# A four-layer graph network on one core: source one-hots in halves, and no work on the last batch of edges

### What does this kernel compute?

```python
# layer 0
Wh = h @ W + b
sim = dot(Wh[row], Wh[col]) / max(norm(Wh[row]) * norm(Wh[col]), EPS)
base = adj_v * softplus(deg_coeff[0] * deg_v + deg_coeff[1]) * (row != col)
prop_pos = segment_sum((base * relu(sim))[:, None] * Wh[col], row)
prop_neg = segment_sum((base * -relu(-sim))[:, None] * Wh[col], row)
# layer 1
aggr = segment_sum(relu(x[src] + edge_attr @ We + be), dst)
# layer 2
msg = concat([hn[src], mlp(edge_z)]);  msg_sum = segment_sum(mlp(msg), dst)
# layer 3, six heads
e = einsum('ehf,hf->eh', leaky_relu(gl[src] + gr[dst], 0.2), att)
p = exp(e - segment_max(e, dst)[dst]);  alpha = p / (segment_sum(p, dst)[dst] + 1e-16)
out = segment_sum(alpha[:, :, None] * gl[src], dst)
```

### What was edited?

In `edge0` VectorE writes each one-hot in two instructions, columns 0 to 1535 and 1536 to 3135, and raises its semaphore after each; TensorE waits for the first before chunk 0 and for the second before chunk 3. The last pair of `edge0` has 6 tiles in place of 16. In every other edge stage the second batch of the last pair is left out on every engine; the same guard stands at the head of each body. The scores of that batch, which the softmax reads, are set to zero by one transfer in `setup`. The softmax still runs over all 816 tiles.

```diff
+USED = -(-E // ROWS)
...
+def empty(last, h):
+    return last and h >= USED - (BATCHES - 2)
+
+def tiles_of(t):
+    return min(2 * B, -(-E // P) - t * 2 * B) if isinstance(t, int) else 2 * B
...
+                sp.wait_ge(zero_ready, 1)
+                for n in range(USED, BATCHES):
+                    sp.dma_start(k.scores_d[:, n:n + 1].rearrange("h a b e -> h (a b) e"), zeros[:, :]
+                                 ).then_inc(zero_stored, 16)
...
             self.gather(nc, pool, t, 0, kept)
-            self.gather(nc, pool, t, 1, kept)
+            if not empty(last, 1):
+                self.gather(nc, pool, t, 1, kept)
...
+    SIDES = (0, 1536, NR)
...
-                    for j in range(PB):
+                    for j in range(tiles_of(t)):
                         nc.gpsimd.indirect_dma_start(
...
-                        pe.wait_ge(hot_v, NV * t + BY_DVE.index(j) + 1)
                         hot, used = slot_v(q, j), used_v
                     for i, (o, w) in enumerate(CHUNKS):
+                        if j in BY_DVE and o in SIDES:
+                            pe.wait_ge(hot_v, 2 * (NV * t + BY_DVE.index(j)) + SIDES.index(o) + 1)
                         mm = pe.matmul(acc[:, i, 0:w], ...
...
-                    for j in range(PB):
+                    for j in range(tiles_of(t)):
                         add_up(t, q, j)
...
                     wait_past(dve, used_v, NV * t + BY_DVE.index(j) + 1 - RING_V)
-                    dve.tensor_scalar(slot_v(q, j)[:, :], k.node_row[:, :], col[q][:, j:j + 1],
-                                      mag[q][:, j:j + 1], ALU.is_equal, ALU.mult).then_inc(hot_v, 1)
+                    for a, b in zip(SIDES, SIDES[1:]):
+                        dve.tensor_scalar(slot_v(q, j)[:, a:b], k.node_row[:, a:b], col[q][:, j:j + 1],
+                                          mag[q][:, j:j + 1], ALU.is_equal, ALU.mult).then_inc(hot_v, 1)
 
                 def products(t, q, m):
-                    dve.wait_ge(gathered[q], 16 * PB * (m + 1))
+                    dve.wait_ge(gathered[q], 16 * (PB * m + tiles_of(t)))
...
                     for h in (0, 1):
+                        if empty(last, h):
+                            continue
                         n = 2 * t + h + 1
-                        if not (last and h):
+                        if not empty(last, h + 1):
```

More of the change, by code:

```diff
@@ L163, in setup @@
             "softplus_arg_ready", "softplus_parts_ready", "fold_in_psum", "x_loaded")
+        zero_ready, zero_stored = c.sems("zeros_ready", "zeros_stored")
+        zeros = c.sb("zeros", [H * B, P])
         w2 = c.sb("deg_v", [P, TILES])
@@ L196, in _ @@
                     sp.dma_start(dst, src).then_inc(loaded, 16)
+                sp.wait_ge(zero_ready, 1)
+                for n in range(USED, BATCHES):
+                    sp.dma_start(k.scores_d[:, n:n + 1].rearrange("h a b e -> h (a b) e"), zeros[:, :]
+                                 ).then_inc(zero_stored, 16)
                 sp.wait_ge(loaded, 16 * len(loads))
+                sp.wait_ge(zero_stored, 16 * (BATCHES - USED))
             @block.gpsimd
@@ L226, in _ @@
                 step = Chain(dve, chain_s)
+                dve.memset(zeros[:, :], 0.0).then_inc(zero_ready, 1)
                 dve.memset(k.eps[:, :], 1e-5)
@@ L876, in body @@
                             rows(t + 2, q, a - 1)
-                        one(t, q, a)
+                        if BY_ACT[a] < tiles_of(t):
+                            one(t, q, a)
                     if more(t, 1):
@@ L895, in one @@
                 def one(t, q, j):
+                    if j >= tiles_of(t):
+                        return
                     wait_past(dve, used_v, NV * t + BY_DVE.index(j) + 1 - RING_V)
-                    dve.tensor_scalar(slot_v(q, j)[:, :], k.node_row[:, :], col[q][:, j:j + 1],
-                                      mag[q][:, j:j + 1], ALU.is_equal, ALU.mult).then_inc(hot_v, 1)
+                    for a, b in zip(SIDES, SIDES[1:]):
+                        dve.tensor_scalar(slot_v(q, j)[:, a:b], k.node_row[:, a:b], col[q][:, j:j + 1],
+                                          mag[q][:, j:j + 1], ALU.is_equal, ALU.mult).then_inc(hot_v, 1)
                 def products(t, q, m):
-                    dve.wait_ge(gathered[q], 16 * PB * (m + 1))
+                    dve.wait_ge(gathered[q], 16 * (PB * m + tiles_of(t)))
                     dve.wait_ge(wc_read, 3 * t + 3)
@@ L912, in both_norms @@
                     dve.tensor_tensor(s[:, 1, :], g[q][:, :, D], wcs[q][:, :, D], ALU.mult).then_inc(norms_done, 1)
-                    wait_past(dve, hot_v, NV * (t - 1))
+                    wait_past(dve, hot_v, 2 * NV * (t - 1))
                     wait_past(dve, hot_a, NA * (t - 1))
@@ L1256, in _ @@
                 ends_apart(pe, body)
-                pe.wait_ge(added[B - 1], BATCHES + 1)
-                sum_up(BATCHES, 1)
+                pe.wait_ge(added[B - 1], USED + 1)
+                sum_up(USED, 0)
             @block.scalar
@@ L1344, in _ @@
                 ends_apart(dve, body)
[L1345 to L1348, removed]
+                onehot(dve, k, oh[0][:, :, :], PAIRS - 1, 0, row).then_inc(oh_ready, 1)
+                add(USED - 1, 1, PAIRS - 2)
+                message(USED, 0)
+                add(USED, 0, PAIRS - 1)
 def edge3a(nc, k):
@@ L1407, in _ @@
                 pairs(sp, body)
-                for h in (0, 1):
-                    sp.wait_ge(kept[h], 16 * PAIRS)
+                sp.wait_ge(kept[0], 16 * PAIRS)
+                sp.wait_ge(kept[1], 16 * (PAIRS - 1))
+                sp.wait_ge(ga.idx_loaded[1], 16 * PAIRS)
+                sp.wait_ge(rows_ready[1], 16 * PAIRS)
+                sp.wait_ge(win_ready[1], 16 * B * PAIRS)
             @block.gpsimd
@@ L1462, in _ @@
                 ends_apart(pe, body)
-                turn_scores(BATCHES, 1)
+                turn_scores(USED, 0)
             @block.scalar
@@ L1497, in _ @@
                 body(PAIRS - 1, False, True)
-                store(BATCHES, 1, BATCHES - 1, PAIRS - 1)
-                for h in (0, 1):
-                    act.wait_ge(stored[h], 16 * PAIRS)
+                store(USED, 0, USED - 1, PAIRS - 1)
+                act.wait_ge(stored[0], 16 * PAIRS)
+                act.wait_ge(stored[1], 16 * (PAIRS - 1))
             @block.vector
```

### What does the profiler show before the change?

The page is one execution under the profiler, slowest core; times in us unless marked ns, Lnnn a source line. Parts: engine busy times, 40 slices in busy tenths (PEclk is TensorE's granted clock), DMA queues, the critical chain, the costliest instruction groups (busy, mean ns, idle before and its releaser), DMA issues. The chain is left out here.

```text
span 5746.1 us, 96033 instructions
## 1 busy us (share of the span) xinstructions
PE 4360.2 (76%) x26671; PEld 3148.2 (55%) x26822; DVE 3838.4 (67%) x6491; ACT 2375.9 (41%) x6303; POOL 3841.1 (67%) x3386
## 2 busy tenths in 40 slices
PE   4999999999688888883555656648888787059997
PEld 3454545555466666663455555535545454059996
DVE  5787778777432222325566666658888887889997
ACT  2888998998400000000444444411111111047774
POOL 4888888888377777760777777747777776145554
PEclk7999999999765666655788887769999999579998
DMA  3333333333111111120111111124444444011111
GB/s 88 75 81 79 76 79 81 77 76 74 21 39 39 39 40 39 39 34 3 40 39 39 39 39 39 39 57 133 131 136 132 131 133 115 24 50 48 48 50 32
DMA packets 488838, 369.53 MB, mean 64 GB/s; under 512 B 354912, under 2 KB 377889, under 8 KB 488793
## 3 DMA queue, kind: packets, MB, share of 16 engines
q1 hardware_dynamic: 377891, 269.65, 16.5%
q0 software_dynamic: 104448, 94.21, 9.0%
q10 hardware_dynamic: 6454, 5.13, 0.3%
HBM read 333.06 MB, written 35.55 MB: 64 GB/s over the span
## 5 line engine op out<-in xcount | busy, mean ns | idle before, releaser
L798 POOL DMA_INDIRECT edge_src_rows<-table_wh,edge_gather_idx x816 | 1117.7, 1370 | 262.4 <-issue 260.1
L692 POOL DMA_INDIRECT edge_src_rows<-table_h,edge_gather_idx x816 | 769.8, 943 | 347.5 <-issue 257.9
L692 POOL DMA_INDIRECT edge3a_src_rows<-table_h,edge3a_gather_idx x816 | 769.9, 944 | 317.3 <-issue 254.8
L692 POOL DMA_INDIRECT edge_cat<-table_hn,edge_gather_idx x816 | 783.3, 960 | 278.9 <-issue 257.9
L826 PE MATMUL edge_sums_ps<-edge_onehot_src,edge_halves 128*128 128x512 bf16 (+1 forms) x4181 | 883.0, 359 | 94.3 <-DVE edge_onehot_src L898 88.7
L1060 DVE TENSOR_TENSOR layers_accT<-layers_accT,edge_sums_ps 64x128 f32 (+1 forms) x1632 | 360.6, 280 | 749.6 <-PE edge_sums_ps L1121 708.1
L826 PEld LDWEIGHTS edge_sums_ps<-edge_onehot_src,edge_halves 128*128 128x128 f16 x4284 | 389.5, 100 | 526.7 <-DVE edge_onehot_src L898 94.3
L898 DVE TENSOR_SCALAR edge_onehot_src<-layer_node_row,edge_src_col,edge_magnitude 128x3136 bf16<-128x3136 f16 x612 | 672.0, 1100 | 1.5 <-PE edge_sums_ps L826 1.5
L865 ACT ACTIVATE edge_onehot_src_act<-edge_distance,edge_magnitude,edge_minus_magnitude 128x3136 bf16<-128x3136 f16 x204 | 612.2, 3001 | 10.4
L1438 PE MATMUL edge3a_z_ps<-Wz,edge3a_both_ends_t 128*128 128x396 f32 x1632 | 589.7, 513 | 6.7 <-DVE edge3a_terms L1525 5.5
L860 ACT ACTIVATE edge_distance<-layer_node_row,edge_src_col 128x3136 f16<-128x3136 f16 x204 | 591.9, 2901 | 2.8 <-ACT edge_onehot_src_act L865 0.4
(11 more groups left out here) (293 smaller groups left out, 7803.3 us busy)
## 6 DMA issues: line engine op xcount, KB each, us to landing
edge_dst_row<-in_dst_row SPq DMA_DIRECT2D x102, 512.0 KB
edge3a_dst_row<-in_dst_row SPq DMA_DIRECT2D x102, 512.0 KB
edge_window<-table_wh SPq DMA_DIRECT2D x816, 32.5 KB
edge_edge_attr<-in_ea SPq DMA_DIRECT2D x102, 256.0 KB
edge3a_window<-table_h SPq DMA_DIRECT2D x816, 32.0 KB
kept_rows<-edge3a_src_rows SPq DMA_DIRECT2D x102, 256.0 KB
edge3b_src_rows<-kept_rows SPq DMA_DIRECT2D x102, 256.0 KB
edge_src_rows<-table_wh,edge_gather_idx POOLq DMA_INDIRECT x816
```

The lines of the kernel that those rows point to most:

```text
L692: nc.gpsimd.indirect_dma_start(self.slot(h, j), None, self.table[:, :], bass.IndirectOffsetOnAxis(ap=self.idx[h][:, j:j + 1], axis=0)).the ...
L798: nc.gpsimd.indirect_dma_start(g[q][:, j, :], None, k.t_wh[:, :], bass.IndirectOffsetOnAxis(ap=idx[q][:, j:j + 1], axis=0)).then_inc(gathe ...
```

### How fast was the old version?

| | us |
|---|---|
| median of 3 runs (5750.54 to 5755.24) | 5751.77 |
| profiled execution, its own time | 5747.9 |
| its span | 5746.1 |
| PE busy | 4360.2 (76%) |
| DVE busy | 3838.4 (67%) |
| POOL busy | 3841.1 (67%) |
| ACT busy | 2375.9 (41%) |
| last sums of `edge0` ready | 1501.2 |
| gathers of `edge1`, first to last | 1538.9 to 2567.9 |
| gathers of `edge2`, first to last | 2737.3 to 3779.1 |
| gathers of `edge3a`, first to last | 3837.1 to 4866.4 |

### What happened to the run time?

Run time went down by 3.1%.

The changed kernel takes 5573.55 us (median of 8 runs, 5570.42 to 5577.73) against 5755.38 us for the kernel before in the same comparison (8 runs): ratio 0.9685, 95% interval 0.9674 to 0.9695. That is 182 us less, where 85 us were forecast.

A forecast was written before the change was run, and what follows sets the result against it. GpSimd's gathers were taken to bound the first edge stage at 27.1 us a pair, with TensorE the next limit. Halves 30 us plus padding 55 us gave 85 us: 5752 - 85 = 5667 us, range 5630 to 5712 us.

The forecast's parts named there:

- the halves' term: First edge stage: one-hots written in two halves save 0.6 us a pair, about 30 us.
- GpSimd fills the pair of batches: First edge stage: 816 gathers, busy 1117.7 us with 262.4 us between them, fill about 27.1 us a pair.
- A gather cannot proceed inside a one-hot: First edge stage: gathers take 1370 ns beside one-hots against 944 ns later; two short one-hots give earlier gaps.
- a fifth of the 6.8 us: First edge stage: if a fifth of gather time spent behind VectorE returns, GpSimd saves 1.4 us a pair.
- the halves cannot bring more than 1.7 us a pair: First edge stage: TensorE's 88.7 us wait for one-hots caps the halves' gain at about 1.7 us a pair.
- VectorE has slack for about 1 us of added cost a pair: First edge stage: halves add perhaps 1 us of fixed cost on VectorE, which has slack.
- The padding returns 55 us: All edge stages: leaving out the padding saves 30 + 7 + 18 = 55 us.
- 30 in three stages: Next three edge stages: one empty batch less in each saves 10.1, 10.2 and 10.1 us of gathers.
- 7 in the last: Last edge stage: one empty batch less saves 7 us of ScalarE's work and waits.
- 18 at the end of the first: End of first edge stage: ten tiles fewer save TensorE 14 us, plus 4 us of waiting.
- The 4 us of TensorE's wait for the last products: End of first edge stage: 16 gathers become 6, saving 4 us of TensorE's 5.61 us wait.
- The rival: First edge stage: gathers grow 0.08 us each, 1.3 us a pair, 66 us, giving 5763 us; chance of slower 0.02.

### Why the prediction missed: the mechanism was right, the size of the halves' term was not

The main cause of the measured 182 us is that GpSimd's gathers set the pace of the first stage, and that cutting VectorE's one-hots in two lets them through faster. A gather went from 1370 to 1088 ns, and a pair of batches from 26.88 to 24.82 us. With only the padding left out the kernel took 5692.29 us; with the one-hots cut as well, but TensorE waiting for both parts, 5579.64 us; with TensorE waiting for each part by itself 5573.55 us. The forecast was 85 us, 55 for the padding and 30 for the halves.

- *GpSimd fills the pair of batches, 27.1 us by the gathers' busy and idle time.* Right: the pair took 26.88 us. With whole one-hots and 12 gathers a pair in place of 16, the pair took 24.84 us and the kernel 5589.03 us, 103 us less than with all 16.
- *A gather cannot proceed inside a one-hot, and two short ones give it earlier gaps.* Right as far as the runs show. In the first stage before, the gathers that overlapped a one-hot took 1647 ns, and those beside an idle VectorE 944 ns. Two instructions are not enough by themselves: cut into 3072 and 64 columns, the gather took 1478 ns and the kernel 5778.91 us.
- *If a fifth of the 6.8 us that a pair's gathers spend behind VectorE comes back, 0.6 us reaches the pair: 30 us.* This step failed. The fifth was assumed and came from no row. (1370 - 1088) x 16 = 4.5 us came back, two thirds of the 6.8, and 2.1 us reached the pair. GpSimd no longer fills the pair after that: with 0.30 us between gathers, 16 x (1088 + 300) ns = 22.2 us of 24.82. TensorE (busy 1190 of 1200 us) and ScalarE (1169) do. VectorE (1168) is as busy, but with whole one-hots and 12 gathers a pair it was busy 1041 us only and the pair was as short, 24.84 us. The term measured 119 us in place of 30.
- *TensorE waited 88.7 us, so the halves cannot bring more than 1.7 us a pair.* This bound was wrong as well, since it took TensorE's busy time as fixed. In the stretch from 120 to 1320 us TensorE's idle time fell from (1200 - 1125.7) / 1200 x 26.88 = 1.66 us a pair to (1200 - 1190.2) / 1200 x 24.82 = 0.20 us, a fall of 1.5 us. Its busy time fell also, from 25.2 to 24.6 us a pair, while the granted clock of the stretch rose from 0.97 to 1.00. The two together are the 2.1 us.
- *VectorE has slack for about 1 us of added cost a pair.* The slack was there, the cost was three times as high. VectorE was busy 938 of the 1200 us before, 21.0 us a pair, and 1168 after, 24.2 us a pair: 3.2 us more. Of a slack of 5.9 us a pair 0.7 is left, and its 252.0 us of waiting for gathered rows fell to 13.1.
- *The padding returns 55 us: 30 in three stages, 7 in the last, 18 at the end of the first.* About right in sum. With the padding alone left out the spans are 53.9 us apart: 9.5, 10.0 and 9.8 us in the three, 8.6 in the last, 3.0 between two stages, 13.2 at the end of the first, 5 less than counted. The 4 us of TensorE's wait for the last products that were to go were 2.5: the wait fell from 5.61 to 3.14 us. The medians are 64.5 us apart (interval of the ratio 0.9871 to 0.9904, 55 to 74 us).
- *The rival: each half pays the whole one-hot's toll on GpSimd's side, gathers grow by 0.08 us each, and the kernel ends slower.* It did not happen with the cut in the middle. It did with the cut at column 3072: gathers grew by 0.11 us against the padding alone, and the pair by 1.87 us.

What stays open: the exact order in which GpSimd and VectorE take turns. The traces show that most long gathers end 0.12 us after a whole one-hot and that, with halves, VectorE's instructions often start just behind a gather, but no run separates who waits for whom. Nor does one separate TensorE from ScalarE as the limit of 24.8 us a pair. And only two cuts were tried, in the middle and at column 3072; a cut into more than two parts was not.

### What carries over to other kernels?

When indirect gathers issued by GpSimd run beside long VectorE instructions like these one-hots, compare the gather's mean with the same gather in a quieter stage; the difference, times their number, bounds what shorter VectorE instructions can return, if GpSimd is busy plus "issue" for the whole period. Here the cut returned two thirds of it on GpSimd, and less than half of that reached the pair before other engines became the limit. Cut evenly: with one piece nearly as long as the whole, the extra short instruction cost both engines and returned nothing. Count what the cut costs VectorE as well, here 3.2 us of a pair of 27. And an engine's idle time is not the most that a change can give it where its granted clock is below 1.

### What did the runs show of the hardware?

- The same gather of 128 rows took 944 ns (median) in stages with 32-bit work on VectorE, and 943 ns (mean of 37) beside a 32-bit product of 1.24 us in the first stage; in the first stage its mean was 1478 ns beside instructions of 3072 and 64 columns, 1368 beside 3136, and 1088 beside 1536 and 1600. The Trainium skill ("SBUF — State Buffer", section "SBUF: two separate sides") has the shared port as a lock held for a whole instruction. The runs agree in that long instructions hold gathers up and halves do so less; 1478 against 1368 ns shows that the number of instructions matters too.
- Cutting has a fixed price. At the end of the first stage, where no gather runs, eleven whole one-hots took 11.16 us (1.01 us each), and five one-hots in halves 6.07 us (1.21 us each), so the second instruction costs 0.2 us, or 2.4 us for the twelve of a pair. The gathers cost VectorE little: one half's own record lasts 673 to 692 ns there, and 700 ns on average over the stage. From the timelines, two instructions of each kernel, before and then after:

```profile
1472.69 2.10 DVE L898 TENSOR_SCALAR edge_onehot_src<-layer_node_row,edge_src_col,edge_magnitude 128x3136 bf16<-128x3136 f16 x2
```

```profile
1350.99 1.28 DVE L924 TENSOR_SCALAR edge_onehot_src<-layer_node_row,edge_src_col,edge_magnitude 128x1536 bf16<-128x1536 f16 x2
```

- TensorE's granted clock was lower where its gaps were larger, but not in strict order. Between 120 and 1320 us it was 0.95 with TensorE busy 1068.4 us (parts of 3072 and 64 columns), 0.97 with 1125.7 us (before), 0.98 with 1116.4 us (padding alone left out), and 1.00 with 1190.2 us (after). These are means over the two levels, 1.2 and 2.4 GHz: before, the clock stood at the lower one for 72 of the 1200 us. Busy time of a pair was 25.6 us at 0.95, 25.2 at 0.97 and 24.6 at 1.00.
